# A two-layer token tower: attention products on quarters of TensorE's array, the causal mask on VectorE, and one sum in 16 made by transfers

### What is the reference?

```python
q = (x @ Wq).reshape(b, n, HEADS, DIM) * DIM ** (-0.5)
kv_scores, indices = _pk(x, Wq_pk, pk_keys)     # best 16 of 64 * 64 summed key scores, softmaxed
ind = indices + offsets[None, None, :, None]
k = jnp.einsum('bnhk,bnhkd->bnhd', kv_scores, keys_table[ind])
v = jnp.einsum('bnhk,bnhkd->bnhd', kv_scores, values_table[ind])
sim = jnp.einsum('bihd,bjhd->bhij', q, k)
sim = jnp.where(causal, sim, neg)               # causal: lower triangle of 64 x 64
attn = jax.nn.softmax(sim, axis=-1)
out = jnp.einsum('bhij,bjhd->bhid', attn, v)
out = out.transpose(0, 2, 1, 3).reshape(b, n, HEADS * DIM)
return out @ Wo
```

### Which lines change?

Logits and values are made tile by tile, and each of their products, as those of the transposed probabilities and of the attended values, takes 64 rows and 64 columns of the array; values, probabilities and outputs of odd tiles change halves. The mask leaves TensorE: VectorE adds it to the logits. Queries use the PSUM tensor of the similarities, and their place moves. The sum at place 10 of each unit is made in a buffer of its own, `moved`, by two plain loads of the `b` part and two accumulating transfers of the `a` part, issued by GpSimd. The first two `tile_b` loads of a unit go ahead of the wait for the thresholds, and some places move by one.

```diff
+D_MOVED = 10
-J_RAW, J_SIMS, J_LOGITS, J_ROWS, J_Q, J_PROBST, J_ATTEND = 2, 5, 8, 12, 15, 19, 22
-A_RAW, A_V, A_PROBS, A_ROWS_OUT, A_OVER, A_Q, A_PROBST = 4, 8, 9, 10, 11, 12, 14
+J_RAW, J_SIMS, J_LOGITS, J_ROWS, J_PROBST, J_ATTEND = 1, 5, 8, 11, 18, 22
+A_RAW, A_Q, A_V, A_PROBS, A_ROWS_OUT, A_OVER, A_PROBST = 3, 4, 8, 9, 10, 10, 13
-SELECT_AT = [9 + 16 * n // SELECT_STEPS for n in range(SELECT_STEPS)]
+SELECT_AT = [8 + 16 * n // SELECT_STEPS for n in range(SELECT_STEPS)]
...
+        moved = sb("moved", [P, 2, BLK])
...
+        def sums(u, d):
+            return u * (PAIRED - 1) + d + 1 - (d >= D_MOVED)
+        def buffer(u, d):
+            return moved if d == D_MOVED else weight[(sums(u, d) - 1) % RING]
...
                 def load_b(u, j):
                     if u > 0:
-                        sp.wait_ge(q["sum_dve"], (u - 1) * PAIRED + (PAIRED - 2 if j < 2 else PAIRED))
+                        sp.wait_ge(q["sum_dve"], sums(u - 1, PAIRED - 3 if j < 2 else PAIRED - 1))
...
+                def load_moved(u):
+                    if u > 0:
+                        sp.wait_ge(q["w_used"], (u - 1) * PAIRED + D_MOVED + 1)
+                    for low in range(2):
+                        j = 2 * pair(D_MOVED)[1] + low
+                        sp.dma_start(moved[:, low], spread(sT_all[u % 3, j * B_ROWS:(j + 1) * B_ROWS, :], 1, A_ROWS)
+                                     ).then_inc(q["moved_in"], 16)
...
                 def first_loads(u):
+                    load_b(u, 0)
+                    load_b(u, 1)
                     sp.wait_ge(q["thr_added"], 16 * (u + 1))
                     load_a(u, 0)
                     load_a(u, 1)
-                    load_b(u, 0)
-                    load_b(u, 1)
...
                     load_a(u, 4)
                     load_a(u, 5)
+                    load_moved(u)
...
+                def add_moved(u):
+                    i = pair(D_MOVED)[0]
+                    pool.wait_ge(q["moved_in"], 32 * (u + 1))
+                    for low in range(2):
+                        pool.dma_start(moved[:, low],
+                                       spread(sT_all[u % 3, NK + i * A_ROWS:NK + (i + 1) * A_ROWS, :], 0, B_ROWS),
+                                       accum_op=ALU.add).then_inc(q["moved_sum"], 16)
...
                     for t in range(TILES):
-                        tt = slice(t * P, (t + 1) * P)
-                        last = mm(side[:, HALF + t * D:HALF + (t + 1) * D], accS[D:P, tt], wo[D:P, w // NBLK, :],
-                                  start=True, stop=True)
+                        at = [slice((2 * t + i) * SEQ, (2 * t + i + 1) * SEQ) for i in range(2)]
+                        for i in range(2):
+                            last = mm(side[half(i), t * SEQ:(t + 1) * SEQ],
+                                      qT[:, w % 2, at[i]], accS[0:D, at[i]], start=True, stop=True)
+                        if t == TILES - 1:
+                            last.then_inc(q["logits_ps"], 1)
+                        for i in range(2):
+                            last = mm(side[half(i ^ (t % 2)), HALF + t * D:HALF + (t + 1) * D],
+                                      accS[D:P, at[i]], wo[D:P, w // NBLK, :], start=True, stop=True)
                     last.then_inc(q["v_ps"], 1)
-                    mm(side[:, 0:HALF], ident_r[:], causal[:].rearrange("p t k -> p (t k)"),
-                       start=True, stop=False)
-                    for t in range(TILES):
-                        for i in range(2):
-                            at = slice((2 * t + i) * SEQ, (2 * t + i + 1) * SEQ)
-                            last = mm(side[i * SEQ:(i + 1) * SEQ, t * SEQ:(t + 1) * SEQ],
-                                      qT[:, at], accS[0:D, at], start=False, stop=t == TILES - 1)
-                    last.then_inc(q["logits_ps"], 1)
...
                     for t in range(TILES):
+                        at = (t % 2) * HALF + (t // 2) * SEQ
                         for i in range(2):
-                            hp = slice(i * SEQ, (i + 1) * SEQ)
-                            last = mm(side[hp, t * SEQ:(t + 1) * SEQ], probs[hp, t, :], ident[hp, hp],
-                                      start=True, stop=True)
+                            last = mm(side[half(i ^ (t % 2)), at:at + SEQ], probs[half(i), t, :],
+                                      ident[half(i), half(i)], start=True, stop=True)
...
+                            keys = half(i ^ (t % 2))
+                            last = mm(side[half(i), at:at + D + 1], probsT[keys, t % 2, jj], values[keys, t, :],
                                       start=True, stop=True)
...
                 def bend(k):
-                    act.wait_ge(q["sum_dve"], k + 1)
-                    a.activation(weight[k % RING][:], weight[k % RING][:], ACT.Prelu, alpha=STEEP
+                    u, d = divmod(k, PAIRED)
+                    if d == D_MOVED:
+                        act.wait_ge(q["moved_sum"], 32 * (u + 1))
+                    else:
+                        act.wait_ge(q["sum_dve"], sums(u, d))
+                    a.activation(buffer(u, d)[:], buffer(u, d)[:], ACT.Prelu, alpha=STEEP
                                  ).then_inc(q["bent"], 1)
...
-                    s.did(v_.reduce_max(top1[:], logits, axis=AX))
-                    s.settle()
                     if w > 0:
                         dve.wait_ge(q["probsT_ps"], w)
-                    v_.tensor_tensor(probs[:], logits, spread(top1[:], 2, SEQ), ALU.subtract
+                    s.did(v_.tensor_tensor(probs[:], logits, spread(causal[:], 1, TILES), ALU.add))
+                    s.settle()
+                    s.did(v_.reduce_max(top1[:], probs[:], axis=AX))
+                    s.settle()
+                    v_.tensor_tensor(probs[:], probs[:], spread(top1[:], 2, SEQ), ALU.subtract
                                      ).then_inc(q["logits_ready"], 1)
...
-                        add_tiles(u, d)
+                        if d != D_MOVED:
+                            add_tiles(u, d)
```

More of the change, by code:

```diff
@@ L520, in memory @@
         wq_all = sb("wq_all", [P, 2, HEADS * D], F32R)
-        causal = sb("causal", [P, TILES, SEQ], F32R)
-        ident_r = sb("ident_r", [P, P], F32R)
+        causal = sb("causal", [P, SEQ])
         acc = [core.ps(f"acc{i}", [P, BLK], scope) for i in range(2)]
@@ L530, in memory @@
             rows_ps rows_ready rows_out thr_added rden_in q_ps q_ready
-            sum_dve bent w_ready w_used acc_scaled
+            sum_dve moved_in moved_sum bent w_ready w_used acc_scaled
             v_ps v_ready logits_ps logits_ready probs_ready probsT_ps probsT_ready
@@ L583, in _ @@
                     split(nc, s, wq_all, wq_in[:])
-                    s.did(nc.vector.tensor_copy(ident_r[:], ident[:]))
                     dve.wait_ge(q["masks_made"], 1)
@@ L587, in _ @@
                         hp = slice(i * SEQ, (i + 1) * SEQ)
-                        s.did(nc.vector.tensor_copy(causal[hp], spread(causal2[hp, i, :], 1, TILES)))
+                        s.did(nc.vector.tensor_copy(causal[hp, :], causal2[hp, i, :]))
                     s.settle()
@@ L605, in memory @@
         tok_rows = sb("tok_rows", [2 * TILES, P])
-        qT = sb("qT", [D, BLK])
+        qT = sb("qT", [D, 2, BLK])
         sT = sb("sT", [P, BLK])
@@ L620, in memory, with half @@
         top1 = sb("top1", [P, TILES])
-        probsT = sb("probsT", [P, TILES, SEQ])
-        rsum = sb("rsum", [P, TILES])
+        probsT = sb("probsT", [P, 2, HALF // 2])
+        rsum = sb("rsum", [P, TILES // 2, 2])
         y = sb("y", [P, TILES, D])
+        def half(i):
+            return slice(i * SEQ, (i + 1) * SEQ)
         def pair(d):
@@ L656, in load_a @@
                     if i >= A_RING:
-                        sp.wait_ge(q["sum_dve"], u * PAIRED + last_with(i - A_RING) + 1)
+                        sp.wait_ge(q["sum_dve"], sums(u, last_with(i - A_RING)))
                     elif u > 0:
-                        sp.wait_ge(q["sum_dve"], (u - 1) * PAIRED + last_with(i + A_TILES - A_RING) + 1)
+                        sp.wait_ge(q["sum_dve"], sums(u - 1, last_with(i + A_TILES - A_RING)))
                     sp.dma_start(tile_a[i % A_RING][:],
@@ L739, in _ @@
                 add_thresholds(0)
+                def add_moved(u):
[5 more added lines that the diff above has]
+                                       accum_op=ALU.add).then_inc(q["moved_sum"], 16)
                 for u in range(UNITS + 1):
+                    if u < UNITS:
+                        pool.wait_ge(q["thr_added"], 16 * (u + 1))
+                        add_moved(u)
                     if u + 1 < UNITS:
@@ L757, in raw_scores @@
                     elif v == 3:
-                        pe.wait_ge(q["q_ready"], 1)
+                        pe.wait_ge(q["rows_ready"], 2)
                     elif v == 2:
@@ L774, in similarities @@
                         pe.wait_ge(q["sims_free"], v)
+                    if v > 1:
```

(67 more changed lines are left out.)

### What did one profiled run look like?

How to read it: one execution, slowest core, us unless ns; L and a number is a source line. 1 busy time by engine, 2 the same in 40 slices (tenths; PEclk the granted TensorE clock), 3 DMA queues, 4 the chain that set the end, 5 groups by cost and what they waited for, 6 DMA issues and landing times. The chain is left out here.

```text
span 5256.8 us, 60807 instructions
## 1 busy us (share of the span) xinstructions
PE 4770.2 (91%) x20293; PEld 2569.8 (49%) x20293; DVE 4582.3 (87%) x12294; ACT 4272.1 (81%) x2922; POOL 369.0 (7%) x224
## 2 busy tenths in 40 slices
PE   4459999999999999999999999999999999324998
PEld 3324444444444444444444444444444444223997
DVE  5589999999999999999999999999999996575677
ACT  2259999999999999999999999999999999112453
POOL 0000000000000000000000000000000000111010
PEclk9999999999999999999999999999999999555999
DMA  5244445444544454445445545554455443000000
GB/s 140 58 123 119 117 120 136 118 117 119 133 117 117 121 129 117 117 121 129 117 117 125 126 117 125 129 128 120 119 128 128 118 116 80 2 0 13 5 5 9
DMA packets 183949, 537.73 MB, mean 102 GB/s; under 512 B 20002, under 2 KB 54131, under 8 KB 182483
## 3 DMA queue, kind: packets, MB, share of 16 engines
q1 hardware_dynamic: 178514, 517.06, 38.6%
q0 software_dynamic: 5120, 16.78, 2.1%
HBM read 497.59 MB, written 69.74 MB: 108 GB/s over the span
## 5 line engine op out<-in xcount | busy, mean ns | idle before, releaser
L866 PE MATMUL acc<-weight,table 128*128 128x512 f32 x8192 | 3636.7, 599 | 27.4 <-ACT weight L949 27.4
L995 DVE TENSOR_TENSOR weight<-tile_a,tile_b 128x2048 f32<-128x2048 f32 x1024 | 2338.1, 2284 | 226.6 <-DMA tile_b<-sT_all 181.0
L866 PEld LDWEIGHTS acc<-weight,table 128*128 128x128 f32 x8192 | 1542.8, 191 | 1845.1 <-issue 1772.4
L943 ACT ACTIVATE weight<-weight 128x2048 f32<-128x2048 f32 x1024 | 1952.4, 1907 | 175.9 <-DVE weight L995 171.8
L949 ACT ACTIVATE weight<-weight 128x2048 f32<-128x2048 f32 x1024 | 1942.1, 1897 | 0.0
L1592 ACT ACTIVATE hidden<-ps_h,b1e 128x512 f32<-128x512 f32 x256 | 170.1, 687 | 184.9 <-PE ps_h L1511 184.8
L746 POOL TENSOR_TENSOR H<-H,y 128x512 f32<-128x512 f32 x64 | 202.2, 3160 | 1545.8 <-DVE y L1088 1545.8
L1537 PEld LDWEIGHTS ps_e<-w,hidden 128*128 128x128 f32 x2048 | 257.8, 192 | 13.8 <-ACT hidden L1592 0.9
L1537 PE MATMUL ps_e<-w,hidden 128*128 128x64 f32 x2048 | 259.3, 273 | 0.4 <-ACT hidden L1592 0.4
L141 ACT ACTIVATE norm_std<-norm_sumsq,eps 128x8 f32<-128x8 f32 x40 | 12.1, 301 | 266.6 <-DVE norm_sumsq L138 266.4
L735 POOL DMA_DIRECT2D sT_all<-rows_all x64 | 50.2, 784 | 2420.0 <-DMA rows_all<-tok_rows 2420.0
(11 more groups left out here) (205 smaller groups left out, 3687.2 us busy)
## 6 DMA issues: line engine op xcount, KB each, us to landing
tile_a<-sT_all SPq DMA_DIRECT2D x512, 512.0 KB, 4.7
tile_b<-sT_all SPq DMA_DIRECT2D x256, 512.0 KB, 9.4
sT_all<-sT SPq DMA_DIRECT2D x64, 512.0 KB, 2.6
rdenB<-rows_all SPq DMA_DIRECT2D x64, 512.0 KB, 12.4
table_sorted<-in_table SPq DMA_DIRECT2D x16, 1024.0 KB, 11.2
table<-table_sorted SPq DMA_DIRECT2D x32, 512.0 KB, 4.6
sT_all<-rows_all POOLq DMA_DIRECT2D x64, 256.0 KB, 4.0
X<-in_x SPq DMA_DIRECT2D x8, 1024.0 KB, 4.7
```

The source lines that it names most:

```text
L866: last = mm(acc[u % 2][:, cc], table[:, jp, i, low, :], weight[k % RING][:, low, cc], start=c == 0, stop=c == CHUNKS - 1)
L943: a.activation(weight[k % RING][:], weight[k % RING][:], ACT.Prelu, alpha=STEEP).then_inc(q["bent"], 1)
L995: v_.tensor_tensor(weight[k % RING][:], spread(tile_a[i % A_RING][:], 1, 2), tile_b[:, 2 * jp:2 * jp + 2], ALU.add).then_inc(q["sum_dve"], 1)
```

### How long did it take before?

| | |
|---|---|
| median time | 5268.41 us |
| profiled execution: its own time / span | 5258.59 us / 5256.8 us |
| busy share of the span: TensorE, VectorE, ScalarE, GpSimd | 91%, 87%, 81%, 7% |
| products of the memory stage (L866, 8192 instructions) | 3636.7 us busy |
| sums of the memory stage (L995, x1024) | 2338.1 us busy |
| bend and exponential (L943 and L949, x1024 each) | 1952.4 and 1942.1 us busy |
| mean granted clock of TensorE | 0.957 of full speed |

### What did the forecast say?

The prediction took TensorE as the limit, with ScalarE taking over near the gain: 1.9 us per unit, 64 times that 122 us, off 5268.4 us gives 5146 us, between 5090 and 5210 us in 8 cases of 10.

### Faster or slower?

The edit saved 2.7% of the run time.

The changed kernel takes 5132.32 us (median of 4 runs, 5113.94 to 5133.1) against 5269.51 us: a ratio of 0.9731, 95% interval 0.9709 to 0.9753. That is 137 us less, 2.1 us for each of the 64 units, against 5146 us predicted in a range of 5090 to 5210. The two profiled executions, from which the rows come, lie 126.6 us apart (spans of 5256.8 and 5130.2 us).

The account below looks back on a forecast made before the run.

Parts of the forecast that it names:

- TensorE is the limit, so its products count: Where the change acts, TensorE goes from group to group without a gap; a unit takes 64.7 us.
- a loss of 1.2 to 3.5 us per unit: TensorE's saving: mask 0.43 us, value products 0.77 to 1.92 us, transposed probabilities and attended values up to 1.15 us more.
- About 1.9 us per unit would reach the end, because ScalarE takes over: Of TensorE's saving 1.9 us per unit, 122 us in all, counts; ScalarE, idle 2.3 us per unit, becomes the limit.
- The moved sum as a side relief with a risk: VectorE loses one sum of 2.28 us in 16 and gains a mask addition of about 0.69 us per unit.
- a chain that might come late: Moved sum: a load of 9.4 us, then two accumulating transfers, at most 16 us; some 26 us must fit into 28 us.
- The accumulating transfers might land late: Moved sum's transfers land about 5 us late per unit, and ScalarE stalls for 3 us more than is won.
- The slower outcome: Late accumulating transfers add 64 times 3 us, making 5460 us; chance of slower 0.08.
- The waits for tile_b would shrink: VectorE's waits for tile_b, 98.3 us in the window or 2.5 us per unit, shrink as its loads start earlier.

### Why was the prediction right, and where its reasons were not?

**The main cause.** Before the change TensorE set the pace (14.4 us without work in 2,500 us), with VectorE and its loads close behind it. Three runs against the kernel before show that the gain needs both halves of the change: the quarters, the mask on VectorE, the earlier `tile_b` loads and the new places without the moved sum gave a ratio of 0.9882, the moved sum alone 0.9984, both 0.9731. The first half takes the limit from TensorE, after which VectorE with its loads sets the pace at 64.0 us per unit; the moved sum takes 2.28 us of work from VectorE in each unit and brings the unit from there to 62.8 us. It was 64.7 us. The first half was run as one, so how much of it is due to the new places or the earlier loads alone was not measured. In the window from 1500 to 4000 us, before, with the moved sum put back on VectorE, and changed (busy us and count of TensorE, weight loads, VectorE, ScalarE, GpSimd, then clock, DMA share, GB/s):

```profile
1500.00:4000.00 2500.00, 2485.62 (x9965) 1213.56 (x9964) 2346.51 (x6950) 2394.69 (x1509) 154.10 (x77) 0.99 0.49 122
1500.00:4000.00 2500.00, 2412.34 (x10650) 1117.06 (x10651) 2388.42 (x7061) 2406.87 (x1524) 80.00 (x78) 0.98 0.50 124
1500.00:4000.00 2500.00, 2439.03 (x10856) 1132.50 (x10855) 2347.76 (x7156) 2442.75 (x1550) 157.67 (x159) 0.99 0.68 160
```

In the changed kernel no engine is busy for the whole window: TensorE, VectorE and ScalarE lie within 4% of its length of each other, and each at times waits for another.

**TensorE is the limit, so its products count: right, with the loss at the upper end of the forecast.** The forecast was a loss of 1.2 to 3.5 us per unit. From start to next start in the units read, values, mask and logits went from 3.43 to 1.10 us, transposed probabilities from 1.07 to 0.63, attended values from 1.08 to 0.62, and the queries, now in another PSUM tensor, from 1.34 to 0.92 us: 3.65 us together. The queries' 0.42 us had not been counted. TensorE's lines before, beside the values, mask and logits of the earlier trace rows:

```profile
2031.64 7.13 PE L866 MATMUL acc<-weight,table 128*128 128x512 f32 x16
...
2043.47 1.50 PE L803 MATMUL side<-hT,wq_all 128*64 128x512 f32 x4
2044.81 7.03 PE L866 MATMUL acc<-weight,table 128*128 128x512 f32 x16
2051.77 1.15 PE L838 MATMUL side<-ident,probs 64*64 64x64 f32 x32
2052.84 5.42 PE L866 MATMUL acc<-weight,table 128*128 128x512 f32 x12
2058.19 1.15 PE L850 MATMUL side<-values,probsT 64*64 64x65 f32 x32
2059.27 7.99 PE L866 MATMUL acc<-weight,table 128*128 128x512 f32 x18
```

On the mean of all units of the window TensorE's busy time fell by less, from 64.4 to 61.3 us per unit. The value products run beside the logits almost for free: 64 instructions now take 1.10 us, and 32 of the logits alone took 1.08 us. The Trainium skill ("TensorEngine Tiling (Array Packing)", section "Tiling Modes") says that tiles of 64 x 64 load weights and multiply independently of one another; the trace agrees, as the attended values lost 0.46 of 1.08 us when they went from two quarters to four.

**About 1.9 us per unit would reach the end, because ScalarE takes over: the size was right, the reason was not.** The unit fell by 64.7 - 62.8 = 1.9 us; 64 times that is 122 us, most of the 137 us between the medians. What held back the rest was at first a new wait, not ScalarE: TensorE stood still for 61.0 us in 2,500, 1.5 us per unit, ahead of the transposition of the token rows, which reuses the PSUM of the logits and waits for VectorE's softmax. Four things of the changed kernel lead to that wait: TensorE comes to this place sooner, the place itself moved one chunk earlier, VectorE has one more pass over the logits (0.68 us for the mask) to do first, and the signal comes after the subtraction, although the mask addition, which ends 1.45 us before it in the unit read, is the last to read that PSUM. Their shares were not measured apart. Moving the transposition two chunks later cut the wait to 8.0 us and the time to 5065.0 us. Only then was ScalarE the limit, busy 2485 of 2,500 us, 61.7 us per unit. In the changed kernel itself two spare ScalarE copies per unit, some 68 us in all, cost 27 to 36 us: ScalarE was near the limit but still had room. That 1.9 us came out exactly is therefore luck: TensorE lost more than was taken, the wait that took some of it back was not foreseen, and without the moved sum VectorE would have held the gain to 0.7 us per unit (64.7 to 64.0).

**The moved sum as a side relief with a risk: here the reasoning failed.** The prediction gave it no term of its own in the sum, only a relief for VectorE and a chain that might come late. In the changed kernel it is worth 66 us by the medians (5198.75 us without it, 5132.32 us with it), since VectorE becomes the limit as soon as TensorE is lighter; put alone into the kernel before, it is worth 0.2%. That it works by VectorE's load and not just by having the softmax ready in time shows in the run with the sum back on VectorE and the transposition two chunks later: 5196.21 us, though the same later place is worth 67 us when the sum is moved. Nor is it the additional buffer: with the sum back on VectorE and six buffers, VectorE waited only 4.2 us of the window for a buffer.

**The accumulating transfers might land late: they did not.** Two of 512 KB were given up to 16 us, 8 us each; they landed in a median of 8.6 us each, side by side, and ScalarE waited 0.0 us for the moved buffer. The slower outcome had no ground in this kernel.

**The waits for tile_b would shrink: true of `tile_b`, but not of VectorE's waits for its tiles.** Those for `tile_b` fell from 98.3 to 37.9 us in the window, but `tile_a`, now behind `tile_b` in the queue, cost 65.0 us. With the sum back on VectorE the two were 44.8 + 24.4 = 69.2 us, so in the changed kernel about 0.8 us per unit of VectorE's gain from a sum less, 2.28 us, was lost again (102.9 us over 39.8 units against 69.2 us over 39.1). The moved sum's transfers, which raised the DMA engines' busy share from 0.50 to 0.68, do not explain this by themselves: with the transposition two chunks later the share was 0.69 and the waits were 45.6 + 24.6 = 70.2 us. What does was not found.

### What carries over to other kernels?

Where three engines are within a few per cent of each other, relief of the limiting one is worth only the distance to the next: count the busy time and the unavoidable waits of the second and third too, and expect two changes that are worth little alone to be worth much together. When an engine gets faster, look at once for the first place at which it now meets a buffer too early, and whether the signal that frees this buffer stands right behind its last reader; here a transposition two chunks later was worth 56 us by the ratios, about as much as the change without its moved sum (62 us). Moving an elementwise sum into a load followed by an accumulating transfer paid here only once the engine so relieved was a limit: 0.2% before, 66 us after.

### What did the runs show that was not expected?

- 64 instructions of 64 x 64 on all four quarters (32 of logits and 32 of values, alternating) took 1.10 us; 32 on two quarters had taken 1.08 us.
- The four products of the queries took 0.92 us from start to next start when they wrote the PSUM tensor of the similarities, straight after the raw scores, and 1.34 us in `side` between two chunks. Why was not tried.
- GpSimd's addition of 128 x 512 (`H` and `y`) took 3254 ns on average before and 1475 ns after; it took 1272 ns with the sum back on VectorE and 3250 ns with the moved sum alone, so the difference comes with the other half of the change. It is off the path, and the cause was not looked for.
- The wait ahead of the token rows cost more than its own time where it was long. In the unit shown TensorE stood still for 3.56 us, its granted clock was 0.50 of full speed, the lower of its two levels, from 2050.3 to 2052.7 us and 1.00 from 2053.3 us on, and the 28 products behind the wait took 13.35 us; those of the next unit, without a wait, took 12.11 us. Standing still is not the only thing that comes before such a fall: with the moved sum alone TensorE never stood still, and the clock was 0.50 from 2032 to 2035 us, behind the values, mask and logits. With the transposition two chunks later the clock was 1.00 over the whole window, with the moved sum and without it.
- The granted clock from 240 to 300 us was 1.00 in the profiled executions of the kernel before and of the one with later rows, and 0.81 or 0.82 in all others, the changed kernel's too; this is why the window from 1500 to 4000 us, at 0.98 or more in all of them, is compared.
